# Attention stage: four banks for transposed scores, two pairs stacked directly, sines in step 3 beside eight units, table products on VectorE, taps in steps 12 to 15

## What was changed

- The six banks of PSUM of scores and transposed scores are shared out anew: two for the units' scores, four for the transposed scores (before four and two). During the first eight units the odd ones use two of the four.
- Pair 1 is stacked directly too; pairs 2 and 3 still go through DRAM. The staging of pairs 4 to 7 waits until the first shift rows have landed.
- Eight units run ahead of the first step instead of ten, none in step 0, two in step 1, eight in step 2, two in each of steps 3 to 9.
- The sines of the tables are taken ahead of step 2 (before: step 9), the exponentials ahead of steps 7, 8 and 9; GpSimd's angle products may start sooner, VectorE's four roundings stand between its first units, and three of the table products move from GpSimd to VectorE.
- The products with the values and the normalisations are cut into halves of 256 queries.
- The eight rounds of taps, two in each of steps 11 to 14, use the two banks of the units; the projections of the first two quads follow step 15.

```diff
+    def vector_sizes(self, dve):
+
         for k, n in enumerate(self.SIZES):
-            pool.wait_ge(self.size_done, k + 1)
+            dve.wait_ge(self.size_done, k + 1)
             if n < self.CHUNKS:
-                after(pool.tensor_tensor(self.a_steps(n), self.a_steps(n), self.channels(self.sizes[n]), M))
+                ins = dve.tensor_tensor(self.a_steps(n), self.a_steps(n), self.channels(self.sizes[n]), ALU.mult)
             else:
-                after(pool.tensor_tensor(self.pz[:, :, :], self.pz[:, :, :], self.sizes[n], M))
-        pool.sem_inc(self.tables_done, 1)
+                dve.wait_ge(self.scaled, 1)
+                ins = dve.tensor_tensor(self.pz[:, :, :], self.pz[:, :, :], self.sizes[n], ALU.mult)
+            ins.then_inc(self.tables_done, 1)
...
-        pe.wait_ge(self.tables_done, 1)
-        if n >= 2:
-            pe.wait_ge(self.gathered, n - 1)
+        pe.wait_ge(self.tables_done, len(self.SIZES))
+        if n >= 1:
+            pe.wait_ge(self.gathered, n)
...
-    LAG = 2 * NJ + 2
+    OPENING = 2 * NJ
+    UNITS_IN = [(0, 0), (1, 1), (4, 4)] + 7 * [(1, 1)] + 6 * [(0, 0)]
+    MAXIMA_IN = {2: 1, 6: 2, 10: 3}
+    TAPS_IN = {11: (0, 1), 12: (2, 3), 13: (4, 5), 14: (6, 7)}
-    SINES_BEFORE, SIZES_BEFORE = 9, (4, 15, 15)
+    SINES_BEFORE, SIZES_BEFORE = 2, (7, 8, 9)
...
-        scores = ctx.enter_context(nc.psum_tensor("scores", [P, 4, BANK], F32))
-        scoresT = ctx.enter_context(nc.psum_tensor("scoresT", [P, 2, BANK], F32))
+        scores = ctx.enter_context(nc.psum_tensor("scores", [P, 2, BANK], F32))
+        scoresT = ctx.enter_context(nc.psum_tensor("scoresT", [P, 4, BANK], F32))
...
+        def unit_banks(u):
+            return scoresT[:, 0:2, :] if u < OPENING and u % 2 else scores[:, 0:2, :]
...
+            direct(sp, qstack, qk_hi, 0, (0, 1), 1)
+            direct(sp, qstack, qk_lo, 0, (2,), 1)
             sp.wait_ge(hi_done, 2)
+            direct(sp, kstack, qk_hi, 1, (0, 2), 1)
             sp.wait_ge(lo_done, 2)
+            direct(sp, kstack, qk_lo, 1, (1,), 1)
...
+            stage(0)
+            fetch(sp, 0, 2)
             sp.wait_ge(hi_done, 4)
             sp.wait_ge(lo_done, 4)
+            sp.wait_ge(shifted[0], 2 * 16)
+            stage(1)
             fetch(sp, 1, 0)
...
+            low_rows(0)
+            low_rows(1)
+            tables.vector_round(dve, 0)
+            low_rows(2)
+            low_rows(3)
+            maxima_kept(0, 1)
+            tables.vector_round(dve, 1)
+            maxima_kept(1, 2)
+            values_kept(0)
+            values_kept(1)
+            maxima_kept(2, 4)
+            tables.vector_round(dve, 2)
+            maxima_kept(4, 6)
+            tables.vector_round(dve, 3)
+            maxima_kept(6, 23)
+            normalise(0, 0)
+            maxima_kept(23, 24)
+            normalise(0, 1)
+            maxima_kept(24, 31)
+            normalise(1, 0)
+            maxima_kept(31, 32)
+            normalise(1, 1)
+            tables.vector_sizes(dve)
+            for n in range(4):
+                taps_kept(n)
+            for half in range(2):
+                normalise(2, half)
+            for n in range(4, tables.ROUNDS):
+                taps_kept(n)
+            for half in range(2):
+                normalise(QUADS - 1, half)
...
+            for u in range(OPENING):
+                unit(u)
+            maxima_of(0)
+            u = OPENING
             for n in range(STEPS):
                 scoresT_of(n, 0)
+                for _ in range(UNITS_IN[n][0]):
+                    unit(u)
+                    u += 1
+                if n > 0:
+                    values(n - 1, 0)
+                if n in TAPS_IN:
+                    tap_round(TAPS_IN[n][0])
                 scoresT_of(n, 1)
+                for _ in range(UNITS_IN[n][1]):
+                    unit(u)
+                    u += 1
                 if n > 0:
+                    values(n - 1, 1)
+                if n in MAXIMA_IN:
+                    maxima_of(MAXIMA_IN[n])
+                if n in TAPS_IN:
+                    tap_round(TAPS_IN[n][1])
+            pe.wait_ge(late_in, 2 * 16)
+            pe.wait_ge(tables.gathered, tables.ROUNDS)
+            pe.wait_ge(normed, 4)
+            for g in range(2):
+                project_out(g, range(NJ))
```

More of the change, by code:

```diff
@@ L493, in attention_stage @@
         v_full, v_done = sem("v_full"), sem("v_done")
-        stacked, staged_in = [sem(f"stacked{k}") for k in range(3)], [sem(f"staged{k}") for k in range(2)]
+        stacked, staged_in = [sem(f"stacked{k}") for k in range(4)], [sem(f"staged{k}") for k in range(2)]
         shifted = [sem(f"shifted{g}") for g in range(QUADS)]
@@ L509, in part, with direct @@
             return tile[:, m, :].bitcast(F32)
-        def direct(eng, stack, tile, m, places):
+        def direct(eng, stack, tile, m, places, pair=0):
             for h in range(2):
                 for k in places:
-                    at = 64 * h + HD * k
-                    eng.dma_start(stack[at:at + HD, 0, :].bitcast(F32), tile[h:h + 8 * HD - 7:8, m, :].bitcast(F32))\
-                       .then_inc(stacked[0], 16)
+                    at, row = 64 * h + HD * k, 2 * pair + h
+                    eng.dma_start(stack[at:at + HD, pair, :].bitcast(F32),
+                                  tile[row:row + 8 * HD - 7:8, m, :].bitcast(F32)).then_inc(stacked[pair], 16)
         def fetch(eng, half, first):
@@ L524, in fetch @@
                     eng.dma_start(stack[64 * h:64 * h + ROWS, 4 * half + first:4 * half + 4, :].bitcast(F32),
-                                  rows[h, :, first:, :]).then_inc(stacked[half + 1], 16)
+                                  rows[h, :, first:, :]).then_inc(stacked[half + 2], 16)
         def wait_values(eng, n):
@@ L595, in _ @@
                 act.wait_ge(qk_full, m + 1)
-                act.activation(qk_hi[:, m, :], scores[:, m, :], ACT.Identity, bias=bqk[:, m:m + 1]).then_inc(hi_done, 1)
+                act.activation(qk_hi[:, m, :], scoresT[:, m, :], ACT.Identity, bias=bqk[:, m:m + 1]).then_inc(hi_done, 1)
                 if m == 1:
@@ L601, in _ @@
                     direct(act, kstack, qk_lo, 1, (1,))
-                    tables.scalar_tanh(act)
+                    tables.scalar_shift(act, 0)
+            for k in range(1, len(tables.SHIFTS)):
+                tables.scalar_shift(act, k)
             tables.scalar_tiny(act)
-            for k in range(len(tables.SHIFTS)):
-                tables.scalar_shift(act, k)
             def shift_rows(g):
@@ L633, in _ @@
                         tables.scalar_size(act, k)
+                if n - 1 in MAXIMA_IN:
+                    shift_rows(MAXIMA_IN[n - 1])
                 exps(n, 0)
-                if i % 8 == 0 and i <= UNITS:
-                    shift_rows(i // 8 - 1)
                 exps(n, 1)
@@ L642, in _, with low_rows, values_kept @@
             dve.tensor_copy(xT[:, 1, :], scoresT[:, 1, :]).then_inc(xT_done[1], 1)
-            dve.wait_ge(tables.params_in, 16)
-            for m in range(TILES):
+            tables.vector_rates(dve)
+            def low_rows(m):
                 dve.wait_ge(hi_done, m + 1)
-                dve.scalar_tensor_tensor(out=qk_lo[:, m, :], in0=scores[:, m, :], scalar=bqk[:, m:m + 1],
+                dve.scalar_tensor_tensor(out=qk_lo[:, m, :], in0=scoresT[:, m, :], scalar=bqk[:, m:m + 1],
                                          in1=qk_hi[:, m, :].bitcast(F32), op0=ALU.add, op1=ALU.subtract)\
                    .then_inc(lo_done, 1)
[L649 to L652, removed]
+            def values_kept(k):
+                dve.wait_ge(v_in, 2 * 16)
                 dve.wait_ge(v_full, k + 1)
@@ L663, in after, with normalise @@
                 dve.wait_ge(own, done[0])
-            def normalise(g):
+            def normalise(g, half):
+                cols = slice(half * S // 2, (half + 1) * S // 2)
                 dve.wait_ge(heads_full, g + 1)
[L667 to L679, removed]
+                after(dve.reciprocal(rall[:, cols], heads[:, g % 2, cols]))
+                after(dve.stream_shuffle(rsum[:, cols], rall[:, cols],
+                                         mask=[HD + r % HD for r in range(2 * HD)]))
@@ L680, in _, with maxima_kept @@
+                dve.tensor_tensor(valsT[:, g, cols], heads[:, g % 2, cols], rsum[:, cols], ALU.mult)\
+                   .then_inc(normed, 1)
+            def maxima_kept(first, end):
+                for u in range(first, end):
                     p, t = u // NJ, u % NJ
                     dve.wait_ge(score_full, u + 1)
-                    dve.tensor_reduce(maxima[:, t, 2 * p:2 * p + 2], scores[:, 2 * (u % 2):2 * (u % 2) + 2, :], AXX,
-                                      ALU.max).then_inc(score_free, 1)
@@ L684, in _, with taps_kept @@
-                if u in NORMS_AFTER:
-                    normalise(NORMS_AFTER[u])
-            normalise(QUADS - 1)
```

(79 more changed lines are left out.)

34 lines of the change are left out of this document (13 added, 21 removed).

## The computation

```python
# block 1
qkv = jnp.einsum('bysd,ed->byse', x, w_qkv) + b_qkv
qkv = qkv.reshape(B, S, NUM_HEADS, 3 * HEAD_DIM).transpose(0, 2, 1, 3)
q, k, v = jnp.split(qkv, 3, axis=-1)
logits = jnp.einsum('bhqd,bhkd->bhqk', q, k) / math.sqrt(HEAD_DIM)
attn = jax.nn.softmax(logits, axis=-1)
vals = jnp.einsum('bhqk,bhkd->bhqd', attn, v)
...
return jnp.einsum('bse,oe->bso', vals, w_out) + b_out
# block 4: the taps K, computed during block 1
dt = jnp.exp(log_dt)
A = -jnp.exp(log_A_real) + 1j * A_imag
dtA = A * dt[:, None]
Cw = Cc * (jnp.exp(dtA) - 1.0) / A
vand = jnp.exp(dtA[..., None] * l)
K = 2.0 * jnp.einsum('hn,hnl->hl', Cw, vand).real
# the whole
h = tok(x)
h = h + delta(layernorm(h)); h = h + experts(layernorm(h))
h = h + convolution(layernorm(h)); h = h + low_rank(layernorm(h))
```

## Baseline

| what | value |
|---|---|
| measured time | 613.27 us, median of 3 (613.14 to 613.3) |
| profiled execution, its own time | 609.01 us |
| its slowest core (core 3), span | 607.1 us |
| other cores, span | 597.1 to 605.5 us |
| granted TensorE clock, mean of the span | 0.858 |
| TensorE busy over the span | 493.9 us (81%) |
| VectorE, ScalarE, GpSimd busy | 322.8, 253.5, 189.1 us |
| first unit of the attention stage starts | 23.00 us |
| first step starts | 50.32 us |
| last copy of taps ends, next stage begins | 162.9 us, 163.2 us |

### Its profile

How to read it: one execution, slowest core, us unless ns; L and a number is a source line. 1 busy time by engine, 2 the same in 40 slices (tenths; PEclk the granted TensorE clock), 3 DMA queues, 4 the chain that set the end, 5 groups by cost and what they waited for, 6 DMA issues and landing times. The chain is left out here.

```text
span 607.1 us, 8515 instructions; the slowest of 8 cores (597.1 to 607.1 us)
## 1 busy us (share of the span) xinstructions
PE 493.9 (81%) x3314; PEld 366.3 (60%) x3314; DVE 322.8 (53%) x678; ACT 253.5 (42%) x413; POOL 189.1 (31%) x121
## 2 busy tenths in 40 slices
PE   7636783887678996986989988668799999998977
PEld 4312221234566764866868887546588888897842
DVE  0873765234767885666683445733843454441520
ACT  1433639461249783261344323135354555521032
POOL 3482760975105401010010101617455511101410
PEclk7955755559559999699799999889799999999989
DMA  4686000000060129321300002005457130000000
GB/s 118 188 197 212 2 2 0 1 2 0 2 191 2 39 41 174 105 59 21 73 2 2 2 1 96 1 10 202 127 167 297 35 77 18 1 1 0 1 0 35
DMA packets 29144, 37.97 MB, mean 63 GB/s; under 512 B 13559, under 2 KB 20130, under 8 KB 28594
## 3 DMA queue, kind: packets, MB, share of 16 engines
q1 hardware_dynamic: 28738, 36.86, 21.7%
q10 hardware_dynamic: 368, 0.59, 0.4%
HBM read 32.56 MB, written 4.46 MB: 61 GB/s over the span
## 5 line engine op out<-in xcount | busy, mean ns | idle before, releaser
L682 DVE TENSOR_REDUCE maxima<-scores 128x2 f32<-128x1024 f32 x32 | 37.7, 1217 | 32.0 <-PE scores L734 31.9
L623 ACT ACTIVATE probs<-scoresT 128x512 f32<-128x512 f32 x64 | 34.8, 596 | 43.9 <-PE scoresT L759 42.5
L759 PE MATMUL scoresT<-qstack,kstack 49*128 49x512 f32 x64 | 28.5, 673 | 27.9 <-ACT probs L623 18.2
L1172 POOL TENSOR_TENSOR ro<-osum,minus_half 128x8 f32<-128x8 f32 x4 | 7.5, 1874 | 137.2 <-DVE osum L1623 137.2
L2314 DVE SCALAR_TENSOR_TENSOR pre<-m_ups,b,up 128x512 f32<-128x512 f32 (+1 forms) x27 | 20.1, 745 | 48.2 <-ACT up L2225 48.0
L2225 ACT ACTIVATE up<-m_ups,b 128x512 f32<-128x512 f32 (+1 forms) x27 | 18.5, 685 | 52.4 <-PE m_ups L2388 52.4
L759 PEld LDWEIGHTS scoresT<-qstack,kstack 49*128 49x128 f32 x64 | 12.4, 269 | 45.4 <-ACT probs L623 28.8
L2382 PE MATMUL m_ups<-m_XT_hi,vg_hi 128*128 128x512 f32 (+1 forms) x60 | 26.7, 445 | 8.2 <-DVE pre L2314 7.4
L734 PE MATMUL scores<-kstack,qstack 48*128 48x512 f32 x64 | 22.2, 669 | 10.9 <-DVE maxima L682 5.1
L734 PEld LDWEIGHTS scores<-kstack,qstack 48*128 48x128 f32 x64 | 9.1, 274 | 31.3 <-issue 17.7
L1208 ACT ACTIVATE qkvg<-g_front 128x512 f32<-128x512 f32 x32 | 18.4, 595 | 22.3 <-PE g_front L1765 14.8
(11 more groups left out here) (381 smaller groups left out, 1375.5 us busy)
## 6 DMA issues: line engine op xcount, KB each, us to landing
qkvg<-in_w SPq DMA_DIRECT2D x9, 704.0 KB, 7.2
late<-g_blocks SPq DMA_DIRECT2D x4, 1024.0 KB
w<-in_w2a SPq DMA_DIRECT2D x9, 256.0 KB
staged<-qk_hi SPq DMA_DIRECT2D x8, 256.0 KB, 5.2
room<-in_fwd SPq DMA_DIRECT2D x1, 2048.0 KB, 10.5
inv<-in_inv SPq DMA_DIRECT2D x1, 2048.0 KB, 15.4
staged<-qk_lo SPq DMA_DIRECT2D x4, 256.0 KB, 5.5
room<-in_Wk SPq DMA_DIRECT2D x1, 1024.0 KB, 11.7
```

What stands on the lines that cost most here:

```text
L623: act.activation(probs[:, n % RING, i, :], scoresT[:, i % 2, :], ACT.Exp, scale=0.25)\
L682: dve.tensor_reduce(maxima[:, t, 2 * p:2 * p + 2], scores[:, 2 * (u % 2):2 * (u % 2) + 2, :], AXX, ALU.max).then_inc(score_free, 1)
L759: pe.matmul(scoresT[:, i % 2, :], kstack[rows, p, t * P:(t + 1) * P], qstack[rows, p, :], start=True, stop=True).then_inc(scoreT_full, 1)
```

## Measured

Change in run time: +1.5%.

| | kernel before | changed kernel |
|---|---|---|
| time, median | 613.28 us (613.14 to 613.3) | 622.28 us (619.28 to 625.62) |
| ratio to before | | 1.0152, 95% interval 1.0109 to 1.0195 |
| profiled execution, its own time | 609.01 us | 625.62 us |
| slowest core, span | core 3, 607.1 us | core 5, 623.8 us |
| first unit / first step starts | 23.00 / 50.32 us | 31.27 / 56.77 us |

A forecast was written before the change was run, and what follows sets the result against it. The prediction took TensorE at half clock, broken by waits, to set the pace of the first 163 us. Its terms, 6.5 - 3 + 6.3 + 5 + 1 = 16 us, took 613.3 to 597 us, range 588 to 606.

The forecast's parts named there:

- the opening: Stretch ahead of the first step: 6.5 us gained on shift rows, 3 us lost on pair 1 and roundings together.
- the steps: From the first step to the next stage: gains of 6.3 us at the sines, 5 at bank waits, 1 at taps.
- The wait for the shift rows: First step's wait for its shift-row DMA: 9.70 us falls to some 3 with later staging held back, gaining 6 to 7.
- the term for VectorE: Ahead of the first step: four roundings between the first units, booked with pair 1's direct stack as 2 to 4 us lost.
- The sines' hole: TensorE's 11.24 us idle during the table sines: eight units at 0.79 us each fill 6.3 us of it.
- The four banks: Transposed scores in the steps: turn-taking waits, about 0.69 us twice per late step, fewer early, go; some 5 us gained.
- The taps: Eight rounds, 1.95 us each at half clock, mostly moved into steps; only closing rounds' small waits go, about 1 us gained.
- The clock: TensorE's granted level: up to 8 us more gained if high for longer, about as much lost if short high stretches vanish.
- The side on which it might end slower: First stage: roundings and shift rows delay step one, sines await GpSimd, taps await VectorE, at half clock: 616 us; slower 0.04.

## Afterwards

### Why the prediction was wrong

**The main cause.** VectorE, which the forecast treated as an engine with room, stands on the path in two places that the change loaded. First, the change lets GpSimd's 128 x 2048 angle products start while VectorE still computes the rates of the taps ahead of the low parts of q and k. Three operations of 0.22 to 0.29 us then took 3.63, 3.53 and 3.60 us, each until a product of GpSimd had ended; the first unit of scores moved from 23.0 to 31.3 us and the first step from 50.3 to 56.8 on the slowest cores, from 47.9 to 56.1 in the mean of the eight. Second, the change moves the last three table products into VectorE's queue, behind its second normalisation and ahead of the taps: 2.28 us and twice 4.2 us, for which TensorE stood still 7.61 us. With the angle products alone held back until all rates were there the kernel went from 1.0152 to 1.0097 of the time before (on another chip, with overlapping intervals), with the table products alone given back to GpSimd to 1.0035, with both to 0.9949 (0.9917 to 0.9981): 12.4 us, more than the whole loss of 9.0 us. The kernel before, with only the rates moved ahead and the angle products let start early, took 14 us more (ratio 1.0231).

The profiled execution of each kernel, as the mean of its eight cores, shows where the time lies:

| kernel | first step starts | from there to the next stage | of it TensorE busy | idle | granted clock |
|---|---|---|---|---|---|
| before | 47.9 us | 113.0 us | 86.4 us | 26.6 us | 0.64 |
| changed | 56.1 | 119.4 | 92.0 | 27.4 | 0.57 |
| changed, angle products behind all rates | 51.2 | 118.9 | 89.0 | 29.9 | 0.61 |
| changed, last table products on GpSimd | 55.8 | 110.6 | 89.0 | 21.6 | 0.61 |
| changed, both of these | 51.0 | 110.8 | 90.5 | 20.3 | 0.59 |
| the same, with six units in step 2 and two in step 10 | 51.1 | 112.0 | 92.8 | 19.2 | 0.56 |
| before, rates ahead and angle products early | 62.2 | 112.7 | 87.0 | 25.7 | 0.63 |

The first fault lies almost wholly ahead of the first step, the second almost wholly behind it. With both mended the opening still loses 3.1 us and the steps gain 2.2, where the forecast had gains of 3.5 and 12.3.

**The opening, forecast as 3 to 4 us of gain in sum, lost 8.2 in the mean of the cores.** The wait for the shift rows, which was to shrink because the staging of the later pairs waits, did so: 9.70 us became 3.25; no run varied the staging alone. The step that failed was the term for VectorE. The forecast priced only the four roundings, at 2 to 4 us together with the stacking of pair 1, from one row that showed 3.48 us for an operation that takes 1.2 us beside an idle GpSimd. It did not apply that row to the other operations that the change brings beside GpSimd. In the Trainium skill, page "SBUF — State Buffer", section "Who interferes with whom", VectorE and GpSimd share one pair of ports. A copy or tensor_scalar in a two-port mode contends with GpSimd, and a tensor_tensor with two SBUF inputs contends with GpSimd's reads. Whoever issues first gets the pair for its whole instruction and the other is blocked; tensor_reduce never contends on this chip. The traces agree on both counts: 3.5 to 3.6 us for tensor_scalar and tensor_tensor, 1.21 us for the tensor_reduce inside a GpSimd product. Even with the angle products held back the first step comes at 51.0 to 51.2 us in the mean, 3 us later than before. There the four roundings take 13.7 us in sum between the first units, one of them 5.42 us, and TensorE waits for the maxima behind them; no run took the roundings out, so this share is read from the trace and not shown by an edit.

**The sines' hole, forecast as 6.3 us of gain.** Eight units were priced by their 0.79 us of TensorE. The pair of banks that the units are left with makes TensorE and VectorE take turns: one unit in 2.12 us, of which 1.32 us are idle. Eight of them outlast ScalarE's sines: the exponentials resume at 76.31 us, the eighth unit of the step starts at 78.39, and the step ends with the next one's first matmul at 81.07. So the wait of 11.24 us became six waits of 1.31 to 1.37 us, 8.0 in sum. The forecast had counted the four banks given and not the two taken away. With six units there, this step became 3.9 us shorter, and the two units cost 4.6 us in the later step that took them, where they wait for VectorE too.

**The four banks, forecast as 5 us.** The mechanism was right: in the steps with two units each, TensorE went through a step in 4.32 us (twice 2.16 us, with no waits) where it took 4.98 us before, both at half clock. The count was not: a late step of the kernel before has one wait of 0.69 us, not two, and all waits of this kind together are 7.0 us on core 3. And the normalisations between the units bring back waits of 1.16, 1.20 and 3.36 us, and the taps on a single pair of banks one of 2.81 us.

**The halved products with the values, which the forecast did not price.** At half clock eight matmuls of 512 columns take 1.86 us from their start to the next one's (55.97 to 57.83), twice eight of 256 columns take 2.02 (59.89 to 60.90 is one half). Over 16 steps that is 2.6 us more at this clock, an estimate from these rows. In the mean of the cores the products with the values keep TensorE busy for 32.3 us instead of 26.5, by this and by the lower clock together.

**The taps, forecast as about 1 us of gain.** They are moved and not removed, as forecast, but the price of a round was taken from one that ran at half clock (1.95 us). Before, four of the eight rounds ran at the high clock, in 1.07 to 1.16 us; inside the steps all eight take 1.97. In the mean of the cores the same 128 matmuls of the taps take 15.8 us instead of 11.7, so the move costs 4.1 us of TensorE. That the tables would be ready was taken for granted, and cost 7.61 us.

**The clock.** The forecast said the size would hang on it, by up to 8 us either way, and the sign was to the bad: from the first step to the next stage the granted clock was 0.57 instead of 0.64 in the mean of the cores. TensorE was busy 92.0 us instead of 86.4, part of it by the halved products and by two more units behind the first step. Idle time hardly changed, 27.4 us against 26.6. With both faults mended idle time fell to 20.3 us, but TensorE was busy 90.5 us at 0.59, so the stretch became only 2.2 us shorter. Six units instead of eight in step 2 left 19.2 us idle, 92.8 us busy and 0.56; the cores of one execution spread from 0.55 to 0.68, so the step from 0.59 to 0.56 is not clear of noise. The Trainium skill, page "TensorE: Matmul & The Clock Gate", section "What's actually happening", says that the gate is set by "how busy the PE has been recently"; here TensorE was busy for 76% of this stretch before and 82% with both faults mended, and was granted the low level, 1.2 GHz, for more of the time, so a higher busy share of the stretch did not by itself bring the high level. Why it fell is not settled: besides the halved products, the order and spacing of the matmuls differ, and no run here varied these alone. Nor is it settled where the 0.5% of the kernel with both faults mended comes from, as its next stage begins no sooner than before (161.8 and 160.9 us).

**The side on which it might end slower** was named as 616 us: roundings and shift rows delaying the first step, the sines waiting for GpSimd's fractions, and the taps waiting in order for VectorE's products. The last of these is what happened, and the first step was late, though by the rates of the taps more than by the roundings; the sines did not wait. The way to a slower kernel was thus half seen and given 4 chances in 100, without a price for any of its parts.

### What to carry to other kernels

When a change lets GpSimd start sooner, list what VectorE runs in that very stretch: each small tensor_scalar or two-input operation there may last as long as GpSimd's whole instruction, 3.6 us for 0.23 in this case. Work taken off GpSimd is only free if the engine that receives it has room at that point of its order, in front of whoever waits. Work that is moved must be priced at the clock of the place where it goes, and a group of matmuls that is cut in two must be priced anew. And a wait of TensorE that is removed is worth its length only if the granted clock stays; take the clock from rows of the stretch, and give the gain a discount while the stretch runs at half clock.

### What was not expected of the hardware

- A tensor_scalar of 128 x 128 on VectorE took 0.22 us alone and 3.63 us beside a tensor_tensor of GpSimd; three operations in a row waited for the ends of three products, one each.
- VectorE's product of two 128 x 2048 tensors took 2.28 us with all operands contiguous and 4.15 to 4.18 us where the output and one input are strided, with GpSimd idle; GpSimd took 4.5 and 5.7 us for the same two.
- From the first step to the next stage the granted clock of TensorE fell from 0.64 to 0.59 (mean of eight cores, one execution each, on two chips) while its busy share rose from 76% to 82%.
